# One decoder kernel, its last attention stage rewritten: maximum as bias of the exponentials, column-tiled values, masks on GpSimd

## What was changed

`softmax_attention` goes and `turned_attention` takes its place.

- The maximum is taken negated and handed to ScalarE as the bias of the exponential, one exponential for each head; the pass that subtracts it is gone.
- The sum of the two masks is made by GpSimd (128 x 128, one batch ahead) instead of VectorE.
- The mixing runs with the values as weights, 32 columns to a head, in four column groups of TensorE, and the result comes out transposed. A second set of matmuls with ones gives the sums, 128 x 128, and VectorE takes the reciprocal of all of them. The transpose of the result and its copy are gone.
- The four groups of turned probabilities have a buffer each; mixing runs two steps behind the scores.
- The bias of the values goes through the output weights once, and GpSimd adds it to `x`.
- Engine programs are written out for all batches instead of looping over pairs.

The diff without the old function's body, the declarations of semaphores and the DMA program:

```diff
-def softmax_attention(nc, sem, core, w, masked, src, later):
...
+def turned_attention(nc, sem, core, w, src, later):
+    B = core.two
+    A, S, T, O = core.bankA, core.bankS, core.bankT, core.bankO
+    there = lambda n: 0 <= n < NB
+    STEPS = range(-4, NB + 2)
+    rows = lambda g: slice(32 * g, 32 * g + 32)
+    heads8 = lambda t: t.rearrange("p (h k) -> p h k", k=P)
+    half = lambda n, hf: core.probs[n % 2][:, hf * 1024:(hf + 1) * 1024]
+    with nc.Block() as block:
...
+        @block.vector
+        def _(dve):
+            def norm_x(n):
+                wait(dve, xT_ready, n - 1)
+                nc.vector.tensor_scalar(core.xn[n % 2][:], tile_of(core.x, n), tile_of(core.mean, n, 1), tile_of(core.rstd, n, 1),
+                                        ALU.subtract, ALU.mult).then_inc(xn_ready, 1)
+            def out_bias():
+                nc.vector.tensor_scalar(B.bvb[:], core.ones[:], w.bv[:, 0:1], None, ALU.mult).then_inc(bvb_ready, 1)
+                dve.wait_ge(bo_mixed, 1)
+                nc.vector.tensor_tensor(B.bog[:], O[:, 256:384], w.bo[:], ALU.add).then_inc(bo_part, 1)
+                dve.wait_ge(bo_part, 1)
+                nc.vector.tensor_scalar(B.bog[:], B.bog[:], core.gate[:, w.gate:w.gate + 1], None, ALU.mult).then_inc(bo_ready, 1)
+            def keys_values(n):
+                wait(dve, projected, n + 1)
+                wait(dve, kz_out, n)
+                nc.vector.scalar_tensor_tensor(out=core.k[:], in0=T[0][:, 0:P], scalar=w.bk[:, 0:1], in1=tile_of(core.key_on, n),
+                                               op0=ALU.add, op1=ALU.mult).then_inc(k_out, 1)
+                if n == 0:
+                    dve.wait_ge(zeroed, 1)
+                wait(dve, mixed, n - 4)
+                nc.vector.tensor_copy(B.vz[n % 5][:].rearrange("p (g s c) -> p g s c", g=GROUPS, c=40)[:, :, :, 0:HD],
+                                      T[0][:, P:2 * P].rearrange("p (g s c) -> p g s c", g=GROUPS, c=HD)).then_inc(v_out, 1)
+            def add_bias(n, hf):
+                wait(dve, scored, 2 * n + hf + 1)
+                wait(dve, bias_ready, n + 1)
+                wait(dve, turned, 4 * (n - 2) + 2 * hf + 2)
+                nc.vector.tensor_tensor(heads8(half(n, hf)), heads8(S[hf][:]), core.bias[n % 2][:].rearrange("p (o k) -> p o k", o=1).to_broadcast([P, 8, P]),
+                                        ALU.add).then_inc(biased, 1)
+            def largest(n, hf):
+                wait(dve, biased, 2 * n + hf + 1)
+                nc.vector.tensor_reduce(out=core.top[n % 2][:, hf * 8:hf * 8 + 8], in_=heads8(half(n, hf)), op=ALU.max, axis=AX, negate=True).then_inc(top, 1)
+            def divide(n):
+                wait(dve, mixed, n + 1)
+                nc.vector.reciprocal(B.recip[:], O[:, 128:256]).then_inc(recip, 1)
+                wait(dve, recip, n + 1)
+                wait(dve, y_ready, n)
+                nc.vector.tensor_tensor(core.oT[:], O[:, 0:128], B.recip[:], ALU.mult).then_inc(o_out, 1)
+            def add_x(n):
+                wait(dve, y_ready, n + 1)
+                wait(dve, x_biased, n + 1)
+                xt = tile_of(core.x, n)
+                nc.vector.scalar_tensor_tensor(out=xt, in0=O[:, 256:384], scalar=core.gate[:, w.gate:w.gate + 1], in1=xt,
+                                               op0=ALU.mult, op1=ALU.add).then_inc(x_new, 1)
...
+            for b in STEPS:
+                if there(b + 1):
+                    keys_values(b + 1)
+                if there(b):
+                    add_bias(b, 0)
+                    largest(b, 0)
+                if there(b - 2):
+                    divide(b - 2)
+                if there(b):
+                    add_bias(b, 1)
+                    largest(b, 1)
+                if there(b - 2):
+                    add_x(b - 2)
+                if there(b + 4):
+                    norm_x(b + 4)
+                if there(b - 2):
+                    new_stats(b - 2)
+                if b == -4:
+                    out_bias()
+            dve.wait_ge(stats_new, NB)
+        @block.gpsimd
+        def _(pool):
+            def mask_bias(n):
+                wait(pool, biased, 2 * n - 2)
+                nc.gpsimd.tensor_tensor(core.bias[n % 2][:], core.key_neg[:, n * P:(n + 1) * P], src[:], ALU.add).then_inc(bias_ready, 1)
+            def spread_k(n):
+                wait(pool, k_out, n + 1)
+                wait(pool, scored, 2 * n - 2)
+                nc.gpsimd.tensor_tensor(core.kz[n % 2][:].rearrange("p (s k) -> p s k", k=P),
+                                        core.k[:].rearrange("p (o k) -> p o k", o=1).to_broadcast([P, PER, P]),
+                                        core.head_of4[:].rearrange("p (s k) -> p s k", k=P), ALU.mult).then_inc(kz_out, 1)
+            def bias_x(n):
+                wait(pool, xn_ready, n + 1)
+                xt = tile_of(core.x, n)
+                nc.gpsimd.tensor_tensor(xt, xt, B.bog[:], ALU.add).then_inc(x_biased, 1)
+            for s in range(5):
+                last = nc.gpsimd.memset(B.vz[s][:], 0.0)
+            last.then_inc(zeroed, 1)
+            for b in STEPS:
+                if there(b + 1):
+                    spread_k(b + 1)
+                    mask_bias(b + 1)
+                if b == 0:
+                    pool.wait_ge(bo_ready, 1)
+                if there(b):
+                    bias_x(b)
+        @block.scalar
+        def _(act):
+            def exponentials(n, hf):
+                wait(act, top, 2 * n + hf + 1)
+                for h in range(8):
+                    part = half(n, hf)[:, h * P:(h + 1) * P]
+                    last = nc.scalar.activation(part, part, ACT.Exp, bias=core.top[n % 2][:, hf * 8 + h:hf * 8 + h + 1])
+                last.then_inc(expd, 1)
+            def keep_turned(n, g):
+                wait(act, turned, 4 * n + g + 1)
+                wait(act, mixed, n)
+                nc.scalar.activation(core.probsT[g][:], T[g % 2][:], ACT.Copy).then_inc(probsT_out, 1)
+            def keep_q(n):
+                wait(act, projected, n + 1)
+                if there(n + 1):
+                    wait(act, xT_ready, n + 2)
+                wait(act, scored, 2 * n - 2)
+                nc.scalar.activation(core.qT[n % 2][:], A[:, 128:256], ACT.Identity, bias=w.bq[:, 0:1], scale=float(HD) ** -0.5).then_inc(q_out, 1)
+            def keep_x(n):
+                wait(act, xT_ready, n + 1)
+                wait(act, projected, n - 1)
+                nc.scalar.activation(core.xnTs[n % 2][:], A[:, 0:128], ACT.Copy).then_inc(xnT_out, 1)
+            for b in STEPS:
+                if there(b - 1):
+                    exponentials(b - 1, 1)
+                    keep_turned(b - 1, 0)
+                if there(b + 1):
+                    keep_q(b + 1)
+                if there(b - 1):
+                    keep_turned(b - 1, 1)
+                if there(b + 2):
+                    keep_x(b + 2)
+                if there(b - 1):
+                    keep_turned(b - 1, 2)
+                    keep_turned(b - 1, 3)
+                if there(b):
+                    exponentials(b, 0)
+        @block.tensor
+        def _(pe):
+            def score(n, hf):
+                if hf == 0:
+                    wait(pe, q_out, n + 1)
+                    wait(pe, kz_out, n + 1)
+                wait(pe, biased, 2 * (n - 1) + hf + 1)
+                for g in range(2):
+                    r = rows(2 * hf + g)
+                    last = nc.tensor.matmul(S[hf][:, g * 512:(g + 1) * 512], core.qT[n % 2][r, :], core.kz[n % 2][r, :], start=True, stop=True)
+                last.then_inc(scored, 1)
+            def turn(n, g):
+                if g == 0:
+                    wait(pe, v_out, min(n + 3, NB))
+                if g % 2 == 0:
+                    wait(pe, expd, 2 * n + g // 2 + 1)
+                wait(pe, probsT_out, 4 * n + g - 1)
+                for s in range(PER):
+                    h = g * PER + s
+                    last = nc.tensor.transpose(T[g % 2][:, s * P:(s + 1) * P], core.probs[n % 2][:, h * P:(h + 1) * P], core.ident[:])
+                last.then_inc(turned, 1)
+            def mix(n):
+                wait(pe, probsT_out, 4 * n + 4)
+                wait(pe, x_new, n)
+                for s in range(PER):
+                    for g in range(GROUPS):
+                        nc.tensor.matmul(O[rows(g), 0:128], B.vz[n % 5][:, g * 160 + 32 * s:g * 160 + 32 * s + 32],
+                                         core.probsT[g][:, s * P:(s + 1) * P], start=(s == 0), stop=False, skip_group_check=True)
+                    for g in range(GROUPS):
+                        last = nc.tensor.matmul(O[rows(g), 128:256], B.ones_of[:, 32 * s:32 * s + 32],
+                                                core.probsT[g][:, s * P:(s + 1) * P], start=False, stop=(s == PER - 1), skip_group_check=True)
+                last.then_inc(mixed, 1)
+            def project_out(n):
+                wait(pe, o_out, n + 1)
```

(221 more changed lines are left out.)

7 lines of the change are left out of this document (2 added, 5 removed).

## The computation

```python
q = _split_heads(query @ Wq.T + bq)      # query: layernorm of x
k = _split_heads(key_in @ Wk.T + bk)     # key_in, value: the context
v = _split_heads(value @ Wv.T + bv)
scores = jnp.einsum('bhqd,bhkd->bhqk', q, k) / jnp.sqrt(jnp.float32(D_K))
scores = jnp.where(pm == 0, jnp.float32(-1000000000.0), scores)   # pm: pad mask by key
scores = scores + src_mask
p_attn = jax.nn.softmax(scores, axis=-1)
x = jnp.einsum('bhqk,bhkd->bhqd', p_attn, v)
x = x.transpose(0, 2, 1, 3).reshape(query.shape[0], -1, H * D_K)
return x @ Wo.T + bo
```

```python
x = x + jnp.tanh(g_xattn[3]) * _L3_xattn_ref(_layernorm(x, axis=-1), ...)
```

## Where the time went without the edit

| | before |
|---|---|
| median of 3 runs | 1793.76 us (1792.6 to 1795.57) |
| profiled execution | 1798.83 us, its span 1796.8 us |
| mean granted clock of TensorE | 0.848 |
| last attention stage in the span | about 1376 to 1712 us |

### Profiler output for the unedited kernel

The page is one execution under the profiler, slowest core; times in us unless marked ns, Lnnn a source line. Parts: engine busy times, 40 slices in busy tenths (PEclk is TensorE's granted clock), DMA queues, the critical chain, the costliest instruction groups (busy, mean ns, idle before and its releaser), DMA issues. The chain is left out here.

```text
span 1796.8 us, 40336 instructions
## 1 busy us (share of the span) xinstructions
PE 1321.7 (74%) x13176; PEld 1087.9 (61%) x13176; DVE 1107.3 (62%) x2682; ACT 748.4 (42%) x1884; POOL 539.9 (30%) x677
## 2 busy tenths in 40 slices
PE   4998974939993477504719999740973999999978
PEld 3886764628993366503617888630971777767756
DVE  6885765325555666432466888640548889899833
ACT  3553533415662365302405555310641444444443
POOL 4221200763442145145513333115441111111100
PEclk9998995969997698657858999955995999999979
DMA  6129300112223300002241000001213000000001
GB/s 197 33 44 166 50 2 1 49 46 67 64 65 85 108 25 1 1 29 71 66 146 37 14 13 10 3 8 52 66 56 100 7 7 6 6 7 6 3 12 35
DMA packets 100729, 79.14 MB, mean 44 GB/s; under 512 B 11376, under 2 KB 94448, under 8 KB 99696
## 3 DMA queue, kind: packets, MB, share of 16 engines
q1 hardware_dynamic: 91632, 58.92, 13.5%
q0 software_dynamic: 8960, 18.43, 3.2%
HBM read 46.77 MB, written 30.55 MB: 43 GB/s over the span
## 5 line engine op out<-in xcount | busy, mean ns | idle before, releaser
L589 ACT ACTIVATE big<-bankS 128x1024 f32<-128x1024 f32 x128 | 131.1, 1024 | 192.9 <-PE bankS L656 192.9
L1407 POOL DMA_INDIRECT outputs<-big,places x152 | 147.6, 971 | 181.1 <-DVE big L1440 176.2
L1457 ACT ACTIVATE key_on<-bankS,b 128x128 f32<-128x128 f32 x528 | 153.3, 369 | 104.1 <-PE bankS L1475 103.0
L1420 DVE COPY big<-w_big 128x512 f32 (+1 forms) x152 | 60.2, 396 | 214.0 <-PEq L1336 93.5
L505 DVE TENSOR_REDUCE xnT<-bankS 128x8 f32<-128x1024 f32 x128 | 156.4, 1222 | 30.7 <-PE bankS L649 30.6
L1475 PE MATMUL bankS<-key_on,big 128*128 128x128 f32 x1056 | 153.7, 287 | 15.7 <-issue 6.4
L649 PE MATMUL bankS<-kz,two 32*128 32x256 f32 x1024 | 151.4, 414 | 9.7 <-ACT two L618 5.1
L1469 PE MATMUL bankT<-ident,big 128*128 128x128 f32 x152 | 43.3, 289 | 153.2 <-DMA big<-rows_in 152.4
L1475 PEld LDWEIGHTS bankS<-key_on,big 128*128 128x128 f32 x1056 | 135.3, 198 | 27.7 <-issue 19.0
L656 PE MATMUL bankS<-two 32*128 32x256 f32 x1024 | 148.0, 406 | 3.9 <-issue 2.8
L408 PE MATMUL bankO<-v,big 128*128 128x96 f32 x1024 | 135.8, 282 | 9.1 <-ACT big L351 9.1
(11 more groups left out here) (296 smaller groups left out, 3211.7 us busy)
## 6 DMA issues: line engine op xcount, KB each, us to landing
big<-rows_in SPq DMA_DIRECT2D x38, 258.0 KB, 2.8
big<-outputs SPq DMA_DIRECT2D x16, 512.0 KB, 4.2
rows_in<-key_neg SPq DMA_DIRECT2D x5, 1548.0 KB, 18.4
ctxT<-in_ctxT SPq DMA_DIRECT2D x96, 64.0 KB, 1.8
w_big<-in_w SPq DMA_DIRECT2D x2, 2304.0 KB, 11.3
w_big<-in_w SPq DMA_DIRECT2D x2, 2048.0 KB, 10.4
outputs<-big,places POOLq DMA_INDIRECT x152
rows_in<-key_neg SPq DMA_DIRECT2D x2, 1032.0 KB, 24.3
```

Source lines behind the costliest of these rows:

```text
L589: nc.scalar.activation(B.probsT[n % 2][:, pair * 1024:(pair + 1) * 1024], ST[:], ACT.Exp).then_inc(expd, 1)
L1407: nc.gpsimd.indirect_dma_start(core.outputs, bass.IndirectOffsetOnAxis(ap=core.places[:, t:t + 1], axis=0), X.y[:, t % 8 * D:(t % 8 + 1) * ...
L1457: last = nc.scalar.activation(X.hT[t.in8 % 4][:, k * P:(k + 1) * P], S[t.slot][:, k * P:(k + 1) * P], w.act, bias=w.b1[:, bass.ds(e * C + ...
```

## Expected

VectorE and TensorE, both nearly full, were taken as the bound. Work near 7.5 us plus 1.2 us of waits makes 8.7 us a batch, saving 48 us over 32 batches, less 3 us for the start: 1749 us, range 1727 to 1779.

## Timing with the edit

The changed kernel takes 1711.97 us (median of 4 runs, 1708.36 to 1714.11), the kernel before 1794.66 us beside it. The profiled execution has a span of 1710.9 us, 85.9 us shorter than before.

The account below looks back on a forecast made before the run.

Parts of the forecast that it names:

- What limits a batch: Last attention stage: VectorE and TensorE both nearly full, 54.0 and 55.9 us busy in 60 us, ScalarE 28.8.
- The work that stays: Per batch of the last attention: 7.3 us on VectorE, 7.3 on TensorE, 7.6 on ScalarE, so three engines near 7.5 us.
- Two prices taken from other stages: Per batch of the last attention: 64 column-tiled mixing instructions take 2.0 us on TensorE, 16 short exponentials 5.0 us on ScalarE.
- the waits: Last attention: about 1.2 us a batch added because each batch passes between the engines many times, giving 8.7 us.
- The start of the stage: Start of the last attention: it takes longer, so 3 us are taken off the gain.
- The way to the other side: Last attention: TensorE, waiting more, drops to the lower clock for half of each batch; near 1820 us, slower given 0.07.

## Looking back

### Why the prediction was wrong in size

**The main cause.** The change took 2 us or more a batch from VectorE and from TensorE at once, the two engines that limited the kernel before at nearly the same height (90% and 93% busy). The batch of the last attention went from 10.12 to 7.37 us, 31 such periods are 85.1 us, and the span of the profiled execution fell by 85.9 us. Each half alone gave little: with the maximum as bias and the old mixing the kernel took 1789.81 us (ratio 0.9977, 0.9956 to 0.9998) and a batch still 10.10 us, since TensorE stayed at 93%; with the column-tiled mixing and all else, but the subtraction back on VectorE, it took 1776.63 us (0.9922, 0.9891 to 0.9954) and a batch 9.49 us, since VectorE stood at 98%. By the medians that is 6 and 19 us alone (the kernel before took 1795.75 us beside them) and 83 us together.

**What limits a batch.** The prediction read VectorE and TensorE as both nearly full. That was right, and the two halves tried alone show it.

**The work that stays.** It summed 7.3 us a batch for VectorE, 7.3 for TensorE and 7.6 for ScalarE. By the busy shares in 50 us, with 7.41 us a batch, the changed kernel has 48.0 / 50 x 7.41 = 7.1, 7.3 and 7.2 us. For VectorE its own terms do not give 7.3: 9.2 less 2.4 for the subtractions and 0.6 for small additions, with a reciprocal of 0.96 us for one of 0.26, is 6.9 us. The total did not rest on it. Two prices taken from other stages of the old trace held: 64 column-tiled instructions took 1.95 us where 2.0 was forecast, and 16 short exponentials 4.77 us where 5.0 was. The Trainium skill, page "ScalarE: Activation LUTs", section "What ACT_TABLE_LOAD costs", gives an activation of a 128 x N tile with a pointer as bias about 280 ns + 0.833 ns x N, and says that back-to-back ones overlap by about 93 ns. An estimate from that page for N = 128 is 387 ns and a distance of 294 ns, and the trace agrees with 389 ns and 0.29 us.

**The step that failed: the waits.** The prediction added 1.2 us of waits to 7.5 us and came to 8.7 us a batch. The changed kernel has 7.41 us, 0.1 us above TensorE's work. 1.1 us of the miss are the waits and 0.2 us the sums; together 1.3 x 32 = 42 us. The forecast was 37 us too long: the 3 us for the start add to the miss, the batch before was 10.12 us and not 10.2, which takes 2.6 us off, and the profiled execution before was 5 us above the median from which the forecast counts: 42 + 3 - 2.6 - 5 = 37.4.

No row was given for the 1.2 us. The rows of the kernel before held 0.7 us, 10.2 us a batch less 9.5 us of TensorE, and its waits from 1440 to 1690 us say what they were (total us, times, longest): (10.0 + 7.1) / 25 = 0.7 us a batch, for copies by ScalarE that TensorE needed in the same step.

```profile
PE bankO L431 <- ACT oT L343: 10.0, 25, 0.4
...
PE bankO L408 <- ACT big L351: 7.1, 22, 0.3
```

The first is the copy of the turned output, which the change removes, the second that of the turned probabilities, which are now mixed a step later. In the changed kernel TensorE's matmuls show no such wait. The waits follow the order of work. The same kernel with the mixing moved to the end of TensorE's step, one batch behind instead of two, took 1783.6 us: there TensorE waits for the update of `x`, VectorE waits 2.30 us for the scores queued behind the mixing, and with the same work a batch is 2.1 us longer. The order of the change has scores of the next batch ahead of the mixing, so VectorE has work while TensorE mixes, and mixes what was copied a step ago. That run moved the mixing in place and in distance together, so which of the two matters more is not shown. The waits that go could have been read from the diff, by writing down who needs whose result in one step and whether it is made in the same step or an earlier one.

**The start of the stage.** 3 us were taken off for a longer start. The profiled executions show none: the first reciprocal comes at 1397.7 us before and 1397.2 us after.

**The way to the other side.** It was feared that TensorE would fall to the lower clock when it waits more. In the changed kernel it waits less, and the granted clock is 1.00 from 1400 to 1615 us. It was the kernel before that lost clock at times: it was granted 0.51, about the lower of the two levels (1.2 of 2.4 GHz), from 1564.6 to 1566.5 us, in a batch that took 11.35 us. Three batches of the 32 took 11.24 to 11.35 us, at a mean granted clock of 0.85, so some 3.5 us of the gain is clock. More waiting did not decide it: with the mixing moved one batch behind TensorE was busy for 77% of a full-clock stretch and was granted 0.83 in eight batches, which took 0.5 us longer each; with the subtraction back on VectorE it was busy for 77% too and had 1.00 from 1400 to 1615 us.

**Other causes.** With its loops written out the kernel before became slower (ratio 1.0035, 1.0014 to 1.0057), but the sum of the masks on VectorE then took 1.38 instead of 0.28 us, so the price of the loops alone is not shown. The sum of the masks on GpSimd is worth 9 us: back on VectorE the changed kernel takes 1721.11 us. ScalarE, which the change filled from 48% to 98%, is no sole limit: with half as many exponentials it was 81% busy and the kernel took 1709.21 us, a ratio to the kernel before of 0.9524 (0.949 to 0.9557) where the full change has 0.952 (0.9502 to 0.9538). TensorE stays 98% busy in both, with VectorE at 96%. TensorE is no sole limit either by the run with the sum back on VectorE: an ordinary batch grew from 7.41 to 7.50 us though TensorE's work is the same. Relieving TensorE alone in the changed kernel was not tried, so that ScalarE would then hold the period is argued from the busy shares and not shown.

### What to carry to other kernels

Where two engines are both above 90% in a stage, price a change by both at once: relief of one alone shows next to nothing. Sum the work that stays on each engine from rows of the same instruction elsewhere in the trace, and give the waits no flat surcharge: walk through one step of the new order and look for a ring, in which a result made late in a step is needed early in the next by an engine that has others' work queued behind it. In the changed kernel there is none, and its period of 7.41 us is within 0.1 us of TensorE's work; with the mixing one batch behind there is one, and the period is its length, 9.51 us. The kernel before lies between, with 0.7 us a batch of short waits for copies on top of TensorE's work.

### What the runs showed of the hardware

An addition of two SBUF tiles of 128 x 128 on VectorE took 0.28 us where GpSimd's 1.3 us product of SBUF tiles started 0.05 us behind it (the kernel before), and 1.38 us where it started 0.04 us ahead (the same kernel with its loops written out, 31 of 32 batches). The Trainium skill, page "SBUF — State Buffer", section "Who interferes with whom", says that a VectorE instruction with two SBUF inputs contends with a GpSimd instruction that reads SBUF, and that issue order decides who blocks. The kernel before with its loops written out agrees, with a median of 1382 ns. In the changed kernel with the sum back on VectorE GpSimd also started 0.03 to 0.04 us ahead by the trace, yet one of the two was longer each time, and not always the same: most often the sum took 0.28 us and the product 1.47 us, and in five of 32 batches the sum took 1.38 to 1.40 us and the product 1.26 to 1.29 us. At that distance the start times of a trace don't tell who is first, and what decides it stays open.
